# A cross-attention and RWKV block on one core: two-head score units, direct stacks, turned norms, a state split by value columns, shared PSUM banks and orders written as lists

**Profiler page.** How to read it: one execution, slowest core, us unless ns; L and a number is a source line. 1 busy time by engine, 2 the same in 40 slices (tenths; PEclk the granted TensorE clock), 3 DMA queues, 4 the chain that set the end, 5 groups by cost and what they waited for, 6 DMA issues and landing times.

```text
span 508.9 us, 6721 instructions
## 1 busy us (share of the span) xinstructions
PE 393.7 (77%) x2512; PEld 266.0 (52%) x2512; DVE 296.2 (58%) x626; ACT 216.9 (43%) x473; POOL 149.4 (29%) x102
## 2 busy tenths in 40 slices
PE   2437668769887998799989888998997996684624
PEld 0402323526564677367756756675666565563613
DVE  1134144246565967497859776966776455754622
ACT  1201433553564367336735763475446546115001
POOL 4100100110444053415241722263025407235240
PEclk9999999857975899589859986987798689779556
DMA  8340240050314032303421150305030003003000
GB/s 265 144 92 1 64 81 3 20 125 1 95 52 94 6 91 73 83 12 86 117 39 52 44 135 1 95 3 135 1 95 11 2 12 82 11 1 93 10 1 11
DMA packets 35953, 29.74 MB, mean 58 GB/s; under 512 B 3536, under 2 KB 33616, under 8 KB 35792
## 3 DMA queue, kind: packets, MB, share of 16 engines
q1 hardware_dynamic: 35776, 25.86, 20.9%
q10 hardware_dynamic: 144, 3.45, 1.7%
HBM read 20.78 MB, written 8.39 MB: 57 GB/s over the span
## 4 chain that ended last, share of the span: by engine, by line
PE 39%; issue 19%; DVE 15%; POOL 10%; DMA 8%; SPq 4%; ACT 4%; POOLq 0%; ACTq 0%
DMA k_stack<-stacks 6%; POOL v_rep L764 5%; DVE top L808 4%; PE o_bank L363 4%; PE r_one L369 4%; PE h_sum L446 3%; PE r_two L501 3%; PE a_even L412 3%; PE o_bank L550 3%; PE r_one L356 2%; PE r_two L369 2%; PE a_odd L389 2%; PE h_even L434 2%; SPq L308 2%; DVE st L902 2%
## 5 line engine op out<-in xcount | busy, mean ns | idle before, releaser
L808 DVE TENSOR_REDUCE top<-a_even 128x2 f32<-128x512 f32 x64 | 44.1, 688 | 46.9 <-PE a_even L412 33.4
L626 ACT ACTIVATE probs<-h_even 128x512 f32<-128x512 f32 x64 | 38.4, 599 | 57.2 <-PE h_even L434 34.6
L412 PE MATMUL a_even<-k_stack,q_stack 48*128 48x256 bf16 x128 | 32.0, 341 | 31.5 <-DMA k_stack<-stacks 26.8
L771 POOL TENSOR_TENSOR hrs<-hvar,mhalf 128x32 f32<-128x32 f32 x8 | 44.4, 5546 | 37.0 <-DVE hvar L928 37.0
L808 DVE TENSOR_REDUCE top<-a_odd 128x2 f32<-128x512 f32 x64 | 43.6, 682 | 12.9 <-PE a_odd L412 12.9
L902 DVE TENSOR_TENSOR_SCAN st<-dec_rep,v_rep 128x1024 f32<-128x1024 f32 x16 | 40.4, 2528 | 11.6 <-ACT dec_rep L697 5.8
L626 ACT ACTIVATE probs<-h_odd 128x512 f32<-128x512 f32 x64 | 38.6, 603 | 18.5 <-PE h_odd L434 17.7
L446 PE MATMUL h_sum<-probs,v_pad 128*32 128x256 f32 x512 | 43.2, 468 | 0.0
L764 POOL TENSOR_TENSOR v_rep<-v_rep,rk 128x1016 f32<-128x1016 f32 x16 | 39.8, 2485 | 0.0
L434 PE MATMUL h_even<-q_stack,k_stack 50*128 50x256 bf16 x128 | 32.6, 346 | 5.8 <-ACT probs L626 5.3
L412 PEld LDWEIGHTS a_even<-k_stack,q_stack 48*128 48x128 bf16 x128 | 7.7, 101 | 54.1 <-DMA k_stack<-stacks 30.5
(11 more groups left out here) (159 smaller groups left out, 825.2 us busy)
## 6 DMA issues: line engine op xcount, KB each, us to landing
v_rep<-values SPq DMA_DIRECT2D x16, 511.5 KB, 5.9
W<-in_weights ACTq DMA_DIRECT2D x1, 3368.0 KB, 11.1
stacks<-parts SPq DMA_DIRECT2D x16, 192.0 KB, 2.4
q_stack<-stacks SPq DMA_DIRECT2D x16, 192.0 KB, 3.5
k_stack<-stacks SPq DMA_DIRECT2D x16, 192.0 KB, 4.5
stacks<-parts SPq DMA_DIRECT2D x16, 128.0 KB, 1.9
xin<-in_x SPq DMA_DIRECT2D x8, 128.0 KB, 2.2
xin<-in_ctx SPq DMA_DIRECT2D x8, 128.0 KB, 2.2
```

What stands on the lines that cost most here:

```text
L412: mm = pe.matmul(a_score[head % 2][:, j * T:(j + 1) * T], q_stack[g.p][e:e + SCORE_ROWS, head // 2, j * 128:(j + 1) * 128], k_stack[g.p][e ...
L626: act.activation(flat(probs[turn % PROBS][:, :, :]), h_score[HEAD_ORDER[turn] % 2][:, :], ACT.Exp, scale=SCORE_SCALE).then_inc(s_probs, 1)
L771: pool.tensor_tensor(hrs[:, :], hvar[:, :], mhalf[:, :], ALU.pow).then_inc(s_hrs, 1)
L808: dve.tensor_reduce(top[:, :, head], a_score[head % 2][:, :].rearrange("p (a t) -> p a t", a=2), AX.X, ALU.max).then_inc(s_top, 1)
```

**Timings so far.**

- median of 3 runs: 512.01 us (505.37 to 515.03)
- span of the profiled execution: 508.9 us
- PE busy: 393.7 us, 77%
- PE weight loads busy: 266.0 us, 52%
- DVE busy: 296.2 us, 58%
- ACT busy: 216.9 us, 43%
- POOL busy: 149.4 us, 29%

**Reference program.**

```python
# layer 0, per batch: C = 128 channels, H = 16 heads of DH = 8, 256 tokens
q  = layer_norm((zt_prev + pos).T);  kv = layer_norm((za + pos).T)
Q, K, V = split(q @ Wq), split(kv @ Wk), split(kv @ Wv)
ctx = softmax(Q @ K.T / sqrt(DH)) @ V
r = ctx @ Wo + q
out = (gelu(layer_norm(r) @ W1 + b1) @ W2 + b2 + r).T          # now 128 tokens x 256 channels
# layer 1: H = 32 heads of S = 8, E = 256 channels, 128 tokens
xn = _ln(x);  sx = shift(xn) - xn
xxx = tanh((xn + sx * maa_x) @ maa_w1) @ maa_w2                # five groups
x5 = xn + sx * (maa_stack + xxx)
w = exp(-exp(time_decay + tanh(x5[1] @ decay_w1) @ decay_w2))
r, k, v, g = x5[3] @ Wr.T, x5[0] @ Wk.T, x5[2] @ Wv.T, silu(x5[4] @ Wg.T)
# scan over the 128 tokens, per head an 8 x 8 state
out = r . (u * k v + s);   s = k v + w * s
x = x + (groupnorm(att) * g) @ Wo.T
x = x + sigmoid(xr @ Wr2.T) * (square(relu(xk @ Wk2.T)) @ Wv2.T)   # xk, xr: second token shift
```

**Change tried.** Nearly the whole body is rewritten; what is computed stays the same.

- **Two-head units.** Head 2u+e lies at rows 64e; one unit is four bf16 matmuls into a pair of banks (128 x 1024), one maximum on DVE and one exp on ACT for both heads. The tops and the turned scores share two such pairs.
- **Direct stacks.** Columns of `Wq` and `Wk` are permuted, and 12 transfers a batch go from `parts` straight to rows `row::8` of the stacks; the spill is gone. The maxima fit in two transfers.
- **Centring-turn norms.** Matmuls with the data as the weights and `center` moving give centred tokens on partitions; ACT squares, DVE sums and multiplies by the power, PE turns back. Variance and spreading matmuls are gone, and the position table is centred once and added on DVE.
- **State by value columns.** Channels are permuted so that a partition holds a k-channel, and `v_rep`, `decay` and `st` are (8 values, 2 halves, 128); one exp fills the decay of four values and serves both scans. The read-out has `st` moving, 256 columns at a time, against `heads_a` and `heads_b` in four column strips, and gives channels on partitions. The own-token bonus is a matmul of r*k with `spread_u`, times v.
- **Mixtures.** `maa_stack` is a row of the weights against a row of ones in `th`; one DVE instruction takes 512 columns in place of four of 128. The second addition and r*k are on POOL.
- **Banks and orders.** Four other banks are handed round by the table `BANKS`; a step waits until the bank's last tenant is read. `AT` gives way to `ORDER`, a list for each engine.

```diff
-PERIOD = 730
-AT = {
-        "read": (3956, 3976), "turn_att": 4198, "o_wo": 4273, "turn2": 4362, "ff_in": 4544, "ff_out": 4576,
+ORDER = {
+        "centre.0 centre.1 centre.2 back.0 centre.3 qk.0 back.1 v.0 centre.4 qk.1 back.2 v.1 centre.5 qk.2 top.0.0 top.0.1 "
...
+def wait_bank(pe, stretch, n):
+    if before[stretch, n]:
+        last, m = before[stretch, n]
+        pe.wait_ge(closes[last], m * 3 + thirds[last] if last in thirds else m + 1)
+def wait_pair(pe, use):
+    if pair_of[use][1]:
+        kind, m, i = pair_of[use][1]
+        pe.wait_ge(s_top if kind == "top" else s_probs, m * UNITS + i + 1)
...
-    sp.dma_start(stacks[a.p, side, :, rows, :], parts[:, part, side, None, :].broadcast_to([128, len(range(PRODUCTS)[rows]), T])
-    sp.dma_start(dst[a.p][64 * e:64 * e + SCORE_ROWS, :, :],
-                 stacks[a.p, side].rearrange("(i e d) r t -> e (d r) i t", e=2, d=D0)[e]).then_inc(s_stacked[a.p], 16)
+    for row in which[part]:
+        sp.dma_start(tile[p][row::8, :, :], parts[p][:, part, side, :]).then_inc(s_stacked[p], 16)
...
-                    pe.matmul(a_even[:, :], w("center"), flat(zsum[:, :, :]), start=True, stop=True).then_inc(s_centred, 1)
-                        mm = pe.matmul(a_odd[:, j * 128:(j + 1) * 128], rstd_a[:, j:j + 1].broadcast_to([128, 128]), ident,
+                            mm = pe.matmul(bank("dev", n)[:, (side * 2 + j) * 128:(side * 2 + j + 1) * 128], xin[p][:, side, j * 128:(j + 1) * 128],
+                                           w("center"), start=True, stop=True)
+                        mm = pe.transpose(bank("nt", n)[:, k * 128:(k + 1) * 128], nrm[:, k, :], ident)
...
+                    for j in range(2):
+                        for e in range(2):
+                            mm = pe.matmul(pair(op, n, part)[:, 2 * e + j, :], q_stack[p][64 * e:64 * e + TOP_ROWS, part, j * 128:(j + 1) * 128],
+                                           k_stack[p][64 * e:64 * e + TOP_ROWS, part, :], start=True, stop=True)
...
-                            mm = pe.matmul(o_bank[:, (half * S1 + d) * 16:(half * S1 + d + 1) * 16], st[:, half, d, :], w("heads"),
+                            mm = pe.matmul(bank("read", n)[quad * QUAD:(quad + 1) * QUAD, 0:E], w(name), flat(st[:, 2 * quad + second, :, :]),
...
+                    pool.tensor_tensor(mixed[p][:, groups, :, :], mixed[p][:, groups, :, :],
+                    pool.tensor_tensor(rkp[:, :, :], rk[p][:, 0], rk[p][:, 1], ALU.mult).then_inc(s_rkp, 1)
+                    dve.tensor_tensor(flat(att[:, :, :]), bank("read", n)[:, 0:E], flat(bon[p][:, :, :]), ALU.add).then_inc(s_att, 1)
+                    act.activation(attsq[:, :, :, :].rearrange("p h d g -> p (h d g)"), bank("ct", n)[:, 0:E], ACT.Square).then_inc(s_asq, 1)
```

More of the change, by code:

```diff
@@ L50 @@
 NW = _at
-NW_A = WCOL["W1"][0]
-PERIOD = 730
-AT = {
[L57 to L65, removed]
-        "read": (3956, 3976), "turn_att": 4198, "o_wo": 4273, "turn2": 4362, "ff_in": 4544, "ff_out": 4576,
[L67 to L77, removed]
-        "var_a": 1541, "nrm": 1586, "left": 1645, "parts": 1720,
-        "top": (1816, 1833, 1845, 1869, 1893, 1998, 2024, 2050, 2056, 2058, 2067, 2082, 2111, 2126, 2155, 2168), "guard": 2185, "ctxq": 2939,
-        "res": 2994, "var_h": 3008, "nrm_h": 3038, "x1": 3113, "norm1": 3180, "xh1": 3210, "sx1": 3229, "mix": (3441, 3455, 3475), "mixed": 3515,
-        "ruk": 3707, "gate": 4040, "scan": (3743, 3817), "rst_high": 3842, "heads": 3957, "attn": 4172, "agg": 4244, "x2": 4251, "xh2": 4273,
-        "xkr": 4424, "y": 4526, "yo": 4545,
-    },
-}
@@ L86 @@
[L86 to L95, removed]
[L98 to L111 removed]
+NW_A = WCOL["Wq"][0]
@@ new lines, in turns, with bank_uses, pair_uses @@
+def turns(engine):
+    for word in ORDER[engine].split():
+        name, n, *part = word.split(".")
+        yield name, int(n), int(part[0]) if part else 0
+def bank_uses():
+    before, last = {}, {}
+    for name, n, part in turns("PE"):
+        stretch = OPENS.get(name) or OPENS.get(f"{name}.{part}")
+        if stretch:
+            bank = int(BANKS[stretch][n])
+            before[stretch, n] = last.get(bank)
+            last[bank] = stretch, n
+    return before
+def pair_uses():
+    uses = [(name, n, part) for name, n, part in turns("PE") if name in ("top", "scores")]
+    return {use: (u % 2, uses[u - 2] if u >= 2 else None) for u, use in enumerate(uses)}
@@ L284, in build, with pair, dma @@
+        def pair(kind, n, i):
+            return pairs[pair_of[kind, n, i][0]]
+        def dma(n, count=1):
+            return n // 2 * (16 * count) + 16 * count
         flat = lambda ap: ap.rearrange("p a t -> p (a t)")
@@ L450, in _ @@
-                if h := due(at, "PE", "turn_sums"):
-                    pe.wait_ge(s_sums, h.n + 1)
+                if op == "scores":
+                    wait_pair(pe, (op, n, part))
+                    if part == 0:
+                        pe.wait_ge(s_guard_in[p], dma(n, 2))
+                    unit = UNIT_ORDER[part]
+                    for j in range(2):
+                        for e in range(2):
+                            mm = pe.matmul(pair(op, n, part)[:, 2 * e + j, :], k_stack[p][64 * e:64 * e + GUARD_ROWS, unit, j * 128:(j + 1) * 128],
+                                           q_stack[p][64 * e:64 * e + GUARD_ROWS, unit, :], start=True, stop=True)
+                    mm.then_inc(s_score_t, 1)
```

1391 lines of the change are left out of this document (751 added, 640 removed), and 88 rows, old and new, of tables (BANKS, ORDER).

**Outcome.** New time over old: 0.791, so faster.

The changed kernel takes **402.6 us** (median of four runs, 398.7 to 402.9); the kernel before took 512.9 in the same session. The ratio is **0.791** (95% interval 0.782 to 0.800), 21% faster. 373 was forecast, in a range of 325 to 420. The profiled execution took 398.7 us, with a span of 396.8.

What follows compares the result with a forecast made beforehand. TensorE's in-order list, often at its lower clock, was taken as the bound: fill 77, middle 180 and drain 113 us make a 370 us span, plus 3.1 us to the median, 373 us; range 325 to 420.

Steps and rivals of the forecast that it cites:

- The count of work: All engines: busy time from new lists; TensorE 32 us a batch, VectorE about 265 in all, ScalarE 187, GpSimd 155.
- rival 4: Shared bank pairs: every handover between tops and scores exposed, 514 us or more, slower than before; chance 0.03.
- 80% or more: Sign to look for: TensorE busy at least 80% of the span.
- The middle, 180: Five batches between last maxima of third and eighth: 135 us of TensorE list / 0.826 x 1.10 = 180 us, against 244.
- a factor 1.10 is stalls: TensorE's list: 44 us of a 48.8 us period before, the rest in-order waits; factor kept for the new lists.
- VectorE lies beside TensorE's list at no cost: VectorE's 33 us a batch taken as hidden under TensorE's 36, costed at nothing.
- Rival 1: TensorE granted 2.4 GHz nearly throughout, VectorE the bound: 332 us of span, 335 in all; chance 0.20.
- The drain, 113: Behind the eighth batch's last maximum: 82 us of TensorE list / 0.8 x 1.10 = 113 us, against 134.
- The fill, 77: Up to the third batch's last maximum: 30 us to the first maximum plus 47 from there, against 131.
- its first part, 30: Fill ahead of the first maximum: 25 us of TensorE list at the lower clock plus 5 for the first load.
- Rival 2: VectorE and GpSimd hold each other up at their shared port: 5 to 20 us more, 393 us; chance 0.15.
- Rival 5: Score matmuls: a unit's two heads run one after the other, 42 us more, 415 us; chance 0.03.

Runs made afterwards that it cites:

- experiment 5: GpSimd's multiplication by k cut to 8 of 128 columns per row in the changed kernel, so states are wrong: 377.7 us, 0.739; the same run as kv_short.
- rst_first: Changed kernel with the last batch's first multiplication by r put ahead of batch 6's group norm power in GpSimd's list: 400.9 us, 0.793.
- hrs_short: Changed kernel with GpSimd's group norm power replaced by a copy, so normed heads are not the reference's: 398.5 us, 0.782.
- drain_lists: Changed kernel with the tail's lists and banks reordered and the last two multiplications by r of states 0 to 3 moved to VectorE: 405.2 us, 0.784.
- all_edits: weights_pieces plus a tail in which batch 7 goes first, and the last two batches' multiplications by k and r on VectorE: 384.7 us, 0.752.
- pe_twice: Changed kernel with the four TensorE matmuls that make r issued three times to the same place: 409.6 us, 0.810.
- kv_short: Changed kernel with GpSimd's multiplication of repeated values by k cut to 8 of 128 columns per row, states not the reference's: 377.7 us, 0.739.
- weights_pieces: Changed kernel with the 3.5 MB weights load in four pieces on SyncE between short transfers, and spread_u later in VectorE's list: 389.5 us, 0.757.

**Why the prediction was near, and where it was not.**

**The count of work** held. Maxima 75.5 us busy (78 forecast), exps at 1.025 us, read-out about 1 us a batch at the higher clock, ScalarE 195 (187), GpSimd 155 (155). No handover of the pairs was exposed as rival 4 would have it: VectorE waited 15 us in all for the maxima's scores, ScalarE 10 for the exps'. TensorE is busy 74% of the span, though, where 80% or more was to be seen.

**The middle, 180 against 173.4, is right by two errors.** The sum was 135 us of list / 0.826 x 1.10. The clock granted there is 0.96, so the list is 140.6 us, and the factor that gives 173.4 is 1.23. The step that failed is "a factor 1.10 is stalls [...] which I keep": it was measured on a list in which TensorE alone was full. With it failed that VectorE lies beside TensorE's list at no cost: some 25 us of the middle TensorE is idle until VectorE is done, against 3 to 4 before, and where VectorE was busy 10 us less the middle was 8 us shorter (experiment 5). These waits took back what the higher clock gave, so that 180 is near 173.4 is luck. Rival 1 (TensorE fast, VectorE the bound) has the middle's clock right and VectorE's share, 88%; it reckoned 332 for the span by letting VectorE fill 90% everywhere and by 25 us of end.

**The drain, 113 against 138, is the term most mis-sized**, and most of the 29.6 us between the median and 373. 82 us of list at 0.84 are 98, so its factor is 1.41. By slices this was readable before: in the earlier trace rows VectorE fades over the last quarter, and TensorE was busy 89 us of 134 there; I divided a list by a clock where waits set the length. Which wait does is not settled. One wait moved (rst_first), both powers gone (hrs_short), a new order (drain_lists, all_edits): 132.5 to 140.2 us are left. All these edits bear mostly on what lies behind the last repeated values, 48 us in the changed kernel. What lies ahead of them they hardly touch: the last transfer `v_rep` starts 81.0 to 84.0 us behind the last maximum in every kernel but `pe_twice` (87.8) and kv_short (74.9). That kernel alone, with less work on both VectorE and GpSimd, shortened the drain clearly, to 125.8, and 9 of its 12 us lie ahead of that transfer.

**The fill, 77 against 85.3**, is missed by its first part, 30 against 37.8; from the first maximum on 47.5 us were measured, 47 forecast. The first part was wrong in both its terms. TensorE was busy 17.9 us of it, not the 25 of a list at the lower level throughout, and idle for 19.9, where I had 5 us "for the first load" and did not ask what the 3.5 MB behind it would hold up. weights_pieces takes 9 us of that idle time away: the first maximum starts at 28.7, the last of the third batch at 75.9. That this is near 30 and 77 is in part luck, since TensorE is busy only 16.6 us ahead of the first maximum there too.

**Rival 2, the port lock,** was sized at 5 to 20 us. In VectorE's busy time it is 32.5 us by the count above (21 instructions, 1.5 us each, where the reckoning had a fifth of 170, or 34, at 1.1: 37 us at most). The step that failed is the discount from 37 to 5 to 20, taken from "a few instructions in 16" before; the same count there gives 14 instructions and 15.7 us, where the reckoning had 25. Both experiments removed 17 to 18 us of it. What it is worth in time is not separated: kv_short's 25 us hold more than this. VectorE's 265 against 289 is mostly this term. The Trainium skill, page "SBUF — State Buffer", section "SBUF: two separate sides", tells of a lock held for a whole instruction; the traces agree as far as that the wait ends with the other engine's instruction.

**Rival 5** (a unit's heads one behind the other costs 42 us) is not supported: score matmuls start in pairs under 0.03 us apart, and issued head by head they cost nothing that shows.

**What to carry to other kernels.**

Don't carry a stall factor from one kernel to a rebuilt one, and give the drain its own: there count the chain, not the list. Before taking an operation off a wait list, look at what else its transfer stands in front of; here moving the wait gained nothing, moving the load gained nothing, and cutting it in pieces between the short transfers gained 3 to 4%. Work put on GpSimd beside a dense VectorE is not free: with 37 us of multiplications there went 18 us of waiting on VectorE, and they took 2.35 us each where VectorE needs 1.21. Before an edit is read as a slope, look in its trace how much it added: the maxima by head added 4 us, not 10.

**What was not expected of the hardware.**

- One transfer of 3.5 MB, issued at 5.1 us on ScalarE's queue, held up inputs issued at 7.3 to 7.6 on SyncE's until 17.4; issued at 23.4, it held up a stack transfer issued at 25.4 until 36.4. In pieces of 0.9 MB (5.2 us each to landing) between the others nothing was late that shows: from the first maximum to the third batch's last it took 47.2 us, against 47.5.
- GpSimd's power of 32 columns takes 5.43 us, and 7.35 to 7.43 beside two scans, which themselves took no longer (4.47 for two). A copy in its place took 2.13 us beside them, 0.21 elsewhere. So the waiting goes both ways, and the power is not free of it.
- A copy of 8 elements a row, with one input, waits on VectorE as instructions with two inputs do: 12 of 16 took about 0.17 us (GpSimd's 0.20), four 1.9 to 2.24, until GpSimd's multiplication ended.
- Executions of one list differ: over six kernels with the same tail the drain is 134.6, 135.5, 135.7, 138.1, 139.3 and 139.3 us, and the middle of four with untouched lists 173.4 to 177.3, at a clock of 0.96 to 0.93. An edit must gain more than that to be seen in one trace.
